# Slot lists blanked in pieces in the unmasked attention, and first operands of three stages loaded in the stage ahead

## The diff under test

- The blanking goes from the masked to the unmasked attention, on SyncE's queue, two pieces of 13 x 128 slots in each half group, 22 in all; the second list has 39 blocks in place of 103, and the first scatter of each list waits for its own blanks.
- The operands of group 0 of the masked attention are loaded in preparation one, behind the stores of its third batch; those of the unmasked attention in preparation two, by ScalarE in its second batch, with the zero fills ahead of them on GpSimd. The inputs of preparation two are loaded in group 8 of the masked attention.
- In the masked attention ScalarE copies the turned maxima and the sums in place of VectorE.
- W1 is loaded and split in the unmasked attention, an expert in each half group: ScalarE makes the high part and GpSimd the rest.
- Three loops over batches (SyncE in both preparations, ScalarE in the second) are written out.

```diff
-BLOCKS = E * PER_E + E - 1
+PLACES = [n * L // SLOTS for n in PASSES]
+BLOCKS = [E * n + E - 1 for n in PLACES]
...
-            "w1p": sb(outer, "w1p", [D, E, 2, NF, P], F32R),
-            "blanked": outer.enter_context(nc.semaphore("blanked")),
+            "blank": sb(outer, "blank", [P, ROW]),
+            "blanked": [outer.enter_context(nc.semaphore(f"blanked{h}")) for h in range(HALVES)],
         }
+
+
+        second = ExitStack()
+        m = {"y": c["y2"][:, :, :, :].rearrange("p b t d -> p b (t d)"), "x": sb(second, "m_x", [P, NT, D], side="right"),
+             "rope": sb(second, "m_rope", [D, 2, L], side="right"), "bqk": sb(second, "m_bqk", [D, 2, 2], side="right"),
+             **{n: sb(second, f"m_{n}", [P, D], side="right") for n in ("wq", "wk", "wv", "wqs", "wks", "bv")},
+             "weights_in": sem("m_weights_in"), "x_in": sem("m_x_in"), "y_in": sem("m_y_in")}
...
+            a = {"many": [sb(first, f"a_many{i}", [P, GH, L], F32R) for i in range(3)],
+                 "one": [sb(first, f"a_one{i}", [P, L], F32R) for i in range(3)],
+                 "v": [sb(first, f"a_v{i}", [P, NT, R]) for i in range(3)],
+                 "operands_in": [sem(f"a_operands_in{i}") for i in range(3)], "v_in": [sem(f"a_v_in{i}") for i in range(3)]}
+            prepare_first(nc, t, s, c, a)
             attend(nc, "a", True, s["q1h"], s["q1l"], s["k1h"], s["k1l"], s["v1"], s["y1"],
-                   float(HD1) ** -0.5, {**t, "slots": s["slots"]}, c)
-        prepare_second(nc, t, s, c)
-        routing = Routing(nc, t, s, c, outer)
-        attend_full(nc, t, s, c, routing)
+                   float(HD1) ** -0.5, {**t, "slots": s["slots"]}, c, a, m)
...
+            prepare_second(nc, t, s, c, m, f)
+            second.close()
+            c["w1p"] = sb(outer, "w1p", [D, E, 2, NF, P], F32R, side="right")
+            routing = Routing(nc, t, s, c, outer)
+            attend_full(nc, t, s, c, routing, f)
...
+def load_full_operands(eng, s, f, g):
+    buf = g % 3
+    for dst, parts in ((f["q"][buf], (s["q2h"], s["q2h"], s["q2l"])), (f["k"][buf], (s["k2h"], s["k2l"], s["k2h"]))):
+        for n, src in enumerate(parts):
+            for j in range(GH):
+                row = P // 2 * (j % 2) + HD2 * n
+                eng.dma_start(dst[row:row + HD2, j // 2, :].bitcast(F32),
+                              src[g, j * HD2:(j + 1) * HD2, :]).then_inc(f["operands_in"][buf], 16)
+
+
+def load_full_values(sp, s, f, g):
+    sp.dma_start(f["v"][g % 3][:, :, :], s["v2"][g].rearrange("p t j r -> p t (j r)")).then_inc(f["v_in"][g % 3], 16)
+
+
+def place_full_ones(eng, f, buf):
+    eng.wait_ge(f["filled"], 2 * buf + 3)
...
-            sp.dma_start(w1[:, :, :, :], t["w1"]).then_inc(w1_in, 16)
-            with sp.Fori(0, B - 2) as b:
-                store(b, True)
-            for b in range(B - 2, B):
-                store(b, False)
+            for b in range(B):
+                store(b, b < B - 2)
+                if b == 2:
+                    load_causal_operands(sp, s, a, 0)
+                    load_causal_values(sp, s, a, 0)
...
-            dve.wait_ge(consts_made, 7)
-            dve.wait_ge(w1_in, 16)
-            for e in range(E):
-                dve.wait_ge(w1_hi_ready, e + 1)
-                dve.tensor_tensor(c["w1p"][:, e, 1, :, :], w1[:, e, :, :], c["w1p"][:, e, 0, :, :].bitcast(F32),
-                                  ALU.subtract).then_inc(w1_lo_ready, 1)
-            dve.wait_ge(w1_lo_ready, E)
+            dve.wait_ge(consts_made, 7 + 3)
...
-            act.wait_ge(w1_in, 16)
-            for e in range(E):
-                nc.scalar.copy(c["w1p"][:, e, 0, :, :], w1[:, e, :, :]).then_inc(w1_hi_ready, 1)
...
+                if s == NG + 4:
+                    fetch_second()
...
+            def fetch_second():
+                sp.dma_start(second["y"], y_d.rearrange("(b g) p l -> b p g l", g=NG)[0]).then_inc(second["y_in"], 16)
+                sp.dma_start(second["x"][:, :, :], t["x"][0].rearrange("(t p) d -> p t d", p=P)).then_inc(second["x_in"], 16)
+                for name in ("wq", "wk", "wv", "wqs", "wks", "bv"):
+                    sp.dma_start(second[name][:, :], t[name]).then_inc(second["weights_in"], 16)
+                for name in ("rope", "bqk"):
+                    sp.dma_start(second[name][:, :, :], t[name]).then_inc(second["weights_in"], 16)
+
+            load_causal_operands(sp, {"q1h": q_hi_d, "q1l": q_lo_d, "k1h": k_hi_d, "k1l": k_lo_d}, loaded, 1)
+            load_causal_values(sp, {"v1": v_d}, loaded, 1)
             if causal:
...
-            def blank_slots(part):
-                of = t["slots"][part // 2].rearrange("(q n p) w -> q p n w", q=2, p=P)[part % 2]
-                act.dma_start(of, c["blank"][:, :].unsqueeze(1).to_broadcast(
-                    [P, BLOCKS * SLOTS // P // 2, ROW])).then_inc(c["blanked"], 16)
+            def take_turned(w, g, hb):
+                if hb == 0:
+                    wait_from(act, max_in, g * 16)
+                act.wait_ge(work_full, w + 1)
+                nc.scalar.copy(rows[ROW_M:ROW_M + GH, hb * HALF:(hb + 1) * HALF].bitcast(F32R),
+                               ps_w[ROW_M:ROW_M + GH, w % NW, :]).then_inc(copied, 1)
+
+            def take_sum(w):
+                act.wait_ge(work_full, w + 1)
+                nc.scalar.copy(den[:, :], ps_w[:, w % NW, :]).then_inc(copied, 1)
 
             def step(s, buf, rnd, has_prev, has_next):
-                if causal and s % 3 == 2 and s // 3 < 2 * HALVES:
-                    blank_slots(s // 3)
...
+                    for n, kind, what in uses[k]:
+                        if kind == "turned":
+                            take_turned(work_base(s) + n, s + 1, what)
+                        if kind == "sum":
+                            take_sum(work_base(s) + n)
+
+            for hb in range(2):
+                take_turned(NU + hb, 0, hb)
             run_steps(step)
             take_raw(GROUPS - 1, 1)
+            take_sum(SUM_AT[GROUPS - 1, 1])
...
+    PARTS = [(p, slice(n, min(n + 13, BLOCKS[p] * SLOTS // P))) for p in range(len(PASSES))
+             for n in range(0, BLOCKS[p] * SLOTS // P, 13)]
...
+            load_full_values(sp, s, loaded, 0)
+            for g in range(1, NB):
+                place_full_ones(sp, loaded, g)
+            load_full_operands(sp, s, loaded, 1)
+            load_full_values(sp, s, loaded, 1)
+
+            def load_w1(e):
+                wait_from(sp, w1_lo_ready, e)
+                sp.dma_start(w1[:, :, :], t["w1"][:, e, :, :]).then_inc(w1_in, 16)
...
-            place_ones(0)
-            load_operands(0)
-            load_v(0)
-            place_ones(1)
-            place_ones(2)
-            load_operands(1)
-            load_v(1)
+            def blank_slots(p, rows):
+                sp.dma_start(s["slots"][p].rearrange("(n p) w -> p n w", p=P)[:, rows, :],
+                             c["blank"][:, :].unsqueeze(1).to_broadcast([P, rows.stop - rows.start, ROW])).then_inc(
+                                 c["blanked"][p], 16)
+
             place_max(0)
             place_max(1)
+            load_w1(0)
             routing.load_weights(sp)
...
+                    if NC * g + ch + 1 < E:
+                        load_w1(NC * g + ch + 1)
+                    for part in PARTS[2 * (NC * g + ch):2 * (NC * g + ch) + 2]:
+                        blank_slots(*part)
...
+            def w1_hi(e):
+                act.wait_ge(w1_in, 16 * (e + 1))
+                nc.scalar.copy(c["w1p"][:, e, 0, :, :], w1[:, :, :]).then_inc(w1_hi_ready, 1)
...
+                if n % NT == 0 and 0 < n <= E * NT:
+                    w1_hi(n // NT - 1)
...
-            pool.memset(ones[:, :], 1.0).then_inc(filled, 1)
-            for i in range(NB):
-                pool.memset(q[i][:, :, :].bitcast(F32), 0.0).then_inc(filled, 1)
-                pool.memset(k[i][:, :, :].bitcast(F32), 0.0).then_inc(filled, 1)
+            for e in range(E):
+                pool.wait_ge(w1_hi_ready, e + 1)
+                pool.tensor_tensor(c["w1p"][:, e, 1, :, :], w1[:, :, :], c["w1p"][:, e, 0, :, :].bitcast(F32),
+                                   ALU.subtract).then_inc(w1_lo_ready, 1)
...
+                if b == 1:
+                    place_full_ones(act, f, 0)
+                    load_full_operands(act, s, f, 0)
...
+            pool.memset(f["ones"][:, :], 1.0).then_inc(f["filled"], 1)
+            for i in range(3):
+                pool.memset(f["q"][i][:, :, :].bitcast(F32), 0.0).then_inc(f["filled"], 1)
+                pool.memset(f["k"][i][:, :, :].bitcast(F32), 0.0).then_inc(f["filled"], 1)
...
+        if b in FIRST:
+            p = PASS_OF[b]
+            pool.wait_ge(self.c["blanked"][p], 16 * len(range(0, BLOCKS[p] * SLOTS // P, 13)))
```

More of the change, by code:

```diff
@@ L127, in build, with sb, sem @@
     with ExitStack() as outer:
-        def sb(ctx, name, shape, dt=F32):
-            return ctx.enter_context(nc.sbuf_tensor(name, shape, dt))
```

(88 more changed lines are left out.)

141 lines of the change are left out of this document (37 added, 104 removed).

## The program it belongs to

```python
def attn(x):                                   # masked, HD = 64, latent 32
    q = einsum('bld,dhk->blhk', x, Wq); c = einsum('bld,dc->blc', x, Wkv_down)
    k = einsum('blc,chk->blhk', c, Wk_up); v = einsum('blc,chk->blhk', c, Wv_up)
    a = softmax(where(causal, einsum('bqhd,bkhd->bhqk', q, k) / sqrt(HD), neg_inf))
    return einsum('bqhd,hdo->bqo', einsum('bhqk,bkhd->bqhd', a, v), Wout)

def ffn(x):                                    # HD = 8, E = 8 experts, K = 2
    q, k, v = rope(x @ Wq + bq), rope(x @ Wk + bk), x @ Wv + bv
    ao = softmax(q k^T / sqrt(HD)) v           # unmasked
    x1 = layernorm(x + ao @ Wo + bo) * g1 + be1
    comb = top2 of softmax(x1 @ Wg + bg), scaled to sum 1
    y = gelu(x1 @ W1[e] + b1[e]) @ W2[e] + b2[e]
    return layernorm(x1 + sum_e comb[e] * y[e]) * g2 + be2

x = x + norm(attn(norm(x)))
x = x + norm(ffn(norm(x)))
```

## Baseline

| what | value |
|---|---|
| median of 3 executions | 2127.44 us (2124.32 to 2131.25) |
| profiled execution | 2136.62 us, span 2134.5 us, granted clock 0.905 |
| PE busy | 1754.4 us (82%) |
| DVE busy | 1511.7 us (71%) |
| ACT busy | 1107.1 us (52%) |
| POOL busy | 828.9 us (39%) |
| masked attention, first instructions | from 131.19 us on |
| preparation two, first load | 889.55 us |
| unmasked attention, first instruction | 1035.44 us |
| slots<-blank, ACT's queue | 4 stores, 6695.0 KB each, 58.4 us to landing |

### One profiled run, no edit

One profiled execution on the slowest core, in us unless ns is written; L12 is line 12 of the kernel. 1 busy time (PEld: TensorE's weight loads), 2 busy tenths in 40 slices (PEclk: granted clock), 3 DMA queues, 4 the chain that ended last, 5 costly groups with the idle time before them and its releaser, 6 DMA issues. The chain is left out here.

```text
span 2134.5 us, 31721 instructions
## 1 busy us (share of the span) xinstructions
PE 1754.4 (82%) x10318; PEld 912.2 (43%) x10318; DVE 1511.7 (71%) x3269; ACT 1107.1 (52%) x2172; POOL 828.9 (39%) x851
## 2 busy tenths in 40 slices
PE   6658989979899898566389999899989988879891
PEld 3234545445455454254133333333333333259891
DVE  3458869868698696267588887787878778626356
ACT  2223545545454454111067777677767776655465
POOL 0005878968788688401200002030203010315764
PEclk9758989989899899687589999999999999999996
DMA  6762492834928420247411100010002100024562
GB/s 199 233 187 46 106 163 56 155 79 111 157 56 149 85 52 16 87 181 264 147 36 26 36 26 26 26 56 27 26 24 63 35 25 20 21 68 118 143 202 79
DMA packets 143456, 192.64 MB, mean 90 GB/s; under 512 B 17346, under 2 KB 103846, under 8 KB 142913
## 3 DMA queue, kind: packets, MB, share of 16 engines
q1 hardware_dynamic: 85504, 154.77, 25.4%
q10 hardware_dynamic: 52800, 27.42, 8.5%
q0 software_dynamic: 4992, 8.48, 1.1%
HBM read 99.63 MB, written 92.24 MB: 90 GB/s over the span
## 5 line engine op out<-in xcount | busy, mean ns | idle before, releaser
L1344 DVE TENSOR_REDUCE f_part_max<-f_ps_m 128x2 f32<-128x1024 f32 x512 | 602.1, 1219 | 177.1 <-PE f_ps_m L1196 173.9
L1306 ACT ACTIVATE f_probs<-f_ps_s 128x512 f32<-128x512 f32 x1024 | 531.7, 602 | 206.9 <-PE f_ps_s L1225 206.3
L920 ACT ACTIVATE a_probs<-a_ps_s 128x512 f32<-128x512 f32 (+1 forms) x608 | 319.4, 575 | 370.3 <-PE a_ps_s L787 237.0
L641 POOL TENSOR_TENSOR a_sums<-a_sums,a_probs 128x512 f32<-128x512 f32 (+3 forms) x416 | 385.6, 964 | 6.1 <-ACT a_probs L920 5.9
L1225 PE MATMUL f_ps_s<-f_q,f_k 64*128 64x512 f32 x1024 | 344.9, 477 | 18.0 <-ACT f_probs L1306 14.3
L783 PE MATMUL a_ps_s<-a_many,a_one 97*128 97x512 f32 (+1 forms) x608 | 269.2, 464 | 39.7 <-DMA a_many<-a_rows 37.5
L737 PE MATMUL a_ps_w<-a_one,a_many 96*128 96x512 f32 (+3 forms) x768 | 262.4, 409 | 41.4 <-DMA a_one<-k1h 21.6
L1225 PEld LDWEIGHTS f_ps_s<-f_q,f_k 64*128 64x128 f32 x1024 | 141.0, 188 | 339.9 <-ACT f_probs L1306 250.8
L944 DVE CUSTOM_DVE_ANT_0 a_masked<-a_ps_w,strip_q 128x384 f32<-128x384 f32 (+3 forms) x512 | 223.4, 485 | 84.7 <-PE a_ps_w L737 84.5
L1238 PE MATMUL f_ps_o<-f_probs,f_v 128*32 128x512 f32 x2048 | 278.5, 616 | 0.0
L1196 PE MATMUL f_ps_m<-f_k,f_q 63*128 63x512 f32 x1024 | 191.0, 439 | 54.4 <-DMA f_k<-k2h 29.8
(11 more groups left out here) (262 smaller groups left out, 1948.7 us busy)
## 6 DMA issues: line engine op xcount, KB each, us to landing
slots<-blank ACTq DMA_DIRECT2D x4, 6695.0 KB, 58.4
a_many<-q1h SPq DMA_DIRECT2D x32, 512.0 KB, 7.3
e_w2s<-in_w2b SPq DMA_DIRECT2D x46, 258.0 KB, 2.8
q1h<-q_hi SPq DMA_DIRECT2D x16, 512.0 KB, 2.6
q1l<-q_lo SPq DMA_DIRECT2D x16, 512.0 KB, 3.9
a_many<-q1l SPq DMA_DIRECT2D x16, 512.0 KB, 10.4
y<-a_y SPq DMA_DIRECT2D x32, 256.0 KB, 2.0
m_y<-y SPq DMA_DIRECT2D x4, 2048.0 KB, 8.0
```

What stands on the lines that cost most here:

```text
L641: eng.tensor_tensor(sums[:, ch, j, lo:HALF], so_far[:, lo:HALF], probs[:, k % NP, j, lo:HALF], ALU.add).then_inc(done, 1)
L920: nc.scalar.activation(probs[:, k % NP, heads, cols], ps_s[:, m % NS, 0:nh * (cols.stop - cols.start)].rearrange("p (j n) -> p j n", j=nh) ...
L1306: nc.scalar.activation(probs[:, n % NP, j, :], ps_s[:, m % NS, :], ACT.Exp, scale=scale).then_inc(exp_done, 1)
L1344: dve.reduce_max(part_max[:, h % 2, i, 2 * pair:2 * pair + 2, kk], ps_m[:, place["max", u] % NW, :, :], AX.X).then_inc(max_taken, 1)
```

## Forecast, written ahead of the run

Stages run one after another on one core, four starting with TensorE waiting for transfers or slowed by them. 14 + 13 + 15 + 45 + 6 - 3 - 5 - 6 = 79 us, so 2127 - 79 = 2048 us; 2020 to 2088 in 8 of 10 cases.

## Measured

Run time went down by 2.7%.

The changed kernel took 2070.44 us (median of 4 executions, 2066.96 to 2072.55) against 2127.6 us of the kernel before; the ratio is 0.9729 with an interval of 0.9709 to 0.975. The forecast was 2048 us. The span of the profiled execution fell from 2134.5 to 2070.7 us, by 63.8 us; that is more than the medians differ by, since the profiled execution of before was 9 us above its median and that of after 2 us.

The account below looks back on a forecast made before the run.

Parts of the forecast that it names:

- The three starts: Starts of masked attention, preparation two and unmasked attention: loading their first inputs in the stage ahead gives 14, 13 and 15 us.
- the drain of the stage ahead: At the stage starts: the rest of TensorE's waits (21.64, 18.68 and 29.84 us), expected to stay.
- The fetch for preparation two: Start of preparation two: first load issued at 889.55 us, computing from 903.17; 13 us to gain.
- The blanks: Masked attention: four stores of 6.7 MB delay the row of maxima; moving them gives about 45 us, clock included.
- the pieces: Unmasked attention: 22 blank stores of 0.9 MB behind the maxima should delay almost nothing; 3 us put on them.
- five waits: Masked attention: TensorE waits 37.5 us in five waits for the row of maxima, delayed by the blank stores.
- the strongest case against the change: Unmasked attention: 22 pieces each hold the scores up 4 us, 88 us for 3, giving 2133 us; slower 0.03.
- The copies on ScalarE: Masked attention: turned maxima and sums go from busy VectorE to ScalarE; 6 us off.
- W1's part: Unmasked attention: W1's split leaves the end of preparation one and adds eight ScalarE copies here, about 5 us.
- ScalarE's 26 issues in preparation two: Middle of preparation two: ScalarE issues 26 transfers, some 10 us, of which 6 count as delay.

## Looking back

### Why the prediction was right in direction and 22 us too low

**The main cause.** The kernel became 57 us faster for two reasons. Four stores of 6.7 MB no longer run in the masked attention, where each held back the small row of maxima that TensorE needs: TensorE waited 8.2 to 9.2 us for it and four groups of heads took 52.5 to 53.2 us instead of 40.1. With that one part of the change alone the masked attention took 43.9 us less and the kernel 2099.67 us instead of 2130.49. And three stages no longer begin with TensorE waiting for loads, which gave 13.3 + 13.6 + 15.2 = 42 us by the traces; of these only the second was also measured by taking it back (12.9 us). It did not become 79 us faster, as forecast, because the masked attention gave 28.6 us and not 51: the early fetch for preparation two stands ahead of such a row in its queue (12.9 us), and in eight groups VectorE's first partial sum took 3.58 us instead of 1.1 us (25 us in all, about 3 us for each). The unmasked attention and the experts, from the first product to the end, became 6.9 us longer.

**The size of the miss is partly luck.** With the fetch issued behind the row the kernel also had no long sum and took 2037.3 us, 33 us less than the changed kernel and 11 us below the forecast. So the other terms were together some 11 us too small, and that hid a third of what the two losses cost. The changed kernel measured a second time was 75 us faster than the kernel before and not 57, with five long sums instead of eight; single gains of a few us are within that spread.

**The three starts: right, with their sizes.** The forecast took 14, 13 and 15 us from the gap between a stage's first instruction and its first product, and left the drain of the stage ahead in place. Measured were 13.3, 13.6 and 15.2 us, and the drain did stay: TensorE still idles 6.85, 5.07 and 14.29 us there. The first figure is loose. The first product of the masked attention came at 127.8 to 131.8 us in traces of kernels that do not differ up to there, and at 145.0 and 142.0 us in two with the loads at the stage's start.

**The fetch for preparation two: the step that failed first.** The forecast took 13 us for the stage's start and no price for the fetch in the masked attention. Its transfers are issued ahead of the row of maxima in the same program of SyncE, so the harm that the forecast had seen in the blanks, a late row, was kept alive by the change itself. The route is mostly another: 8.2 us went by in which SyncE issued the fetch and had not yet issued the row. TensorE waited 9.81 us for the row, the granted clock of the group was 0.87, and it took 52.4 us instead of 39.5. With the same fetch issued right behind the row the group took 39.54 us, and the kernel 2037.3 us; with the fetch back in its own stage 2050.2 us. In the changed kernel the early fetch was a gain of 13.7 us and a loss of 12.9.

**The blanks: right in mechanism, the gain in the masked attention a little under-sized.** The forecast was 45 us less 3 for the pieces. The four slow groups had cost 50.7 us over ordinary ones, close to four times the 13 us that the forecast read for one store. One of its five waits, 3.4 us at the first group, had nothing to do with the stores and stayed. With the blanks alone moved, the masked attention gained 43.9 us although it had four more long sums than before. The whole kernel gained only 30.8 us: the unmasked attention and the experts took 8.1 us more in that trace, for a reason that was not traced, and the two profiled executions lay 6 us above and 3 us below the medians that give the 30.8 us. The pieces themselves cost the changed kernel nothing that shows: with the blanks put back into the masked attention the unmasked one ran at the same 23.9 us for a half group. So the strongest case against the change, each of the 22 pieces holding the scores up by 4 us, did not come. The two large stores put back there cost 9.5 and 8.3 us, less than the 12.4 to 13.1 us of each before. The first did so by another path: ScalarE took 4.26 us to issue it instead of 0.4, TensorE waited 3.25 us for ScalarE, and the group had a long sum. Behind the second TensorE waited 4.9 us for the row. Why the same store held the row back less in that kernel is open.

**The copies on ScalarE: a small gain, and it was covered.** The forecast took 6 us off. Where no sum was long, groups with ScalarE's copies took 39.5 us against 40.1 before, 0.6 us in each of 15, or 9 us. With the copies alone put back on VectorE such groups took 39.8 us in the mean, so 0.3 to 0.6 us a group, or 4 to 9 us, is what the runs allow. But more than half of the groups of the changed kernel had a long sum or followed one. The forecast had no term for the long sums, which cost 25 us: it read VectorE and TensorE as busy shares, and those do not show that a sum of VectorE can wait behind GpSimd's. A first idea, that ScalarE's copies cause the long sums, was wrong: three kernels with them had 0, 0 and 1. With the sum replaced by a fill every ordinary group behind the first took 39.7 to 39.8 us, which shows that the long sum makes the slow groups. A falling clock is not needed for it: a group with a long sum took 42.3 us beside 39.5 us in one trace, both at a granted clock of 1.00.

**The unmasked attention and preparation two: near.** The first eight half groups, in which W1 is split, went from 23.4 to 23.9 us, 4 us for a forecast of 5; they stayed at 23.4 us with the pieces alone and at 23.9 us without the pieces, so it is W1's part. ScalarE's 26 issues in preparation two, put at 6 us, cost 0.3 us: from its first product to the last store it took 123.5 us before and 123.8 us after. Some 3 us of the rest of the span were not traced.

**What stays open.** What decides whether a sum is long. It happened 2 times of 15 in the kernel before, 8 and 5 times in two executions of the changed kernel, 6 times with the blanks alone moved, and 0 or 1 times in four variants. In one trace sums that started 0.72 us after GpSimd's took 1.11 us and others that started 0.75 us after them took 3.58 us, but in other traces 0.75 us went with 1.1 us and 0.72 us with 3.58 us too.

### What to carry to other kernels

Before a fetch is moved into an earlier stage, look for the small transfer on a critical chain that will be issued behind it, and place the fetch right after that one: here the place alone was worth 12.9 us and the bytes nothing. Judge a part of a change by the time of each group or stage between equal events, not by the time of the kernel, in which a gain and a loss of some 20 us can hide each other. When groups of equal work come in two lengths, compare the rows of a short and a long one; the instruction that differs is soon found.

### What the runs showed of the hardware

- The blanks are issued by ScalarE and the row of maxima by SyncE, and still TensorE waited for the row: 37.5 us in all with the stores and 3.4 us without them. The Trainium skill, page "DMA: Bandwidth & Descriptors", section "Issuing engines are not separate DMA queues", says that transfers of all issuing engines run on the same 16 DMA engines and interleave; the trace agrees. A row issued 37.5 us behind a store was used by TensorE 11.4 us later, about 9 us before that store landed, where 2.7 us pass without a store.
- VectorE's first partial sum of a group, a tensor_tensor of 128x512 with both inputs in SBUF, took 1.1 us (0.9 us twice) or 3.57 to 3.59 us in the first 15 groups of all traces that have it, beside GpSimd's sums, which take about 1.3 us each there, and nothing between. In the last group, where it starts 0.2 us and not 0.7 us after one of GpSimd's, it took 1.6 us. The Trainium skill, page "SBUF — State Buffer", section "Who interferes with whom", says that a VectorE instruction with two SBUF inputs contends with a GpSimd instruction that reads SBUF. The trace agrees: the step between the two lengths is that of whole GpSimd instructions (2.5 us, or about two of 1.3). In the long case VectorE misses two of them in a row.
- An idle time of TensorE of 1.50 us was followed by a stretch of 4.2 us at a mean granted clock of 0.56, in which a product took 0.63 us instead of 0.40. After other long sums the clock stayed at 1.00.
- One of four issues of a large store kept ScalarE for 4.26 us and the other three for 0.39 us each, in one kernel. TensorE waited 3.25 us for ScalarE behind the long one. What makes the difference was not traced.
